# Out-of-table row numbers for the empty places of an edge list, and a bounds check on the gathers

**Profile.** One profiled execution on the slowest core, in us unless ns is written; L12 is line 12 of the kernel. 1 busy time (PEld: TensorE's weight loads), 2 busy tenths in 40 slices (PEclk: granted clock), 3 DMA queues, 4 the chain that ended last, 5 costly groups with the idle time before them and its releaser, 6 DMA issues. The chain is left out here.

```text
span 2869.5 us, 44288 instructions
## 1 busy us (share of the span) xinstructions
PE 2217.8 (77%) x9605; PEld 1412.0 (49%) x9605; DVE 2185.3 (76%) x7098; ACT 1348.6 (47%) x3211; POOL 1798.5 (63%) x1837
## 2 busy tenths in 40 slices
PE   7999766666777988888888668878887588878882
PEld 3555345433444544333333346656665466656661
DVE  8999678777765938888888837777778667777777
ACT  2777530000003445555555366666662556665653
POOL 1777377777771017777777157777774377777770
PEclk6999868888787999999999767888888778888886
DMA  2333233333333443333333144444442344444441
GB/s 82 88 83 92 83 94 105 105 105 105 105 104 101 153 137 103 103 103 103 104 103 104 54 145 131 137 138 130 138 131 60 108 131 139 131 138 130 138 113 45
DMA packets 157182, 315.74 MB, mean 110 GB/s; under 512 B 34429, under 2 KB 97129, under 8 KB 157033
## 3 DMA queue, kind: packets, MB, share of 16 engines
q0 software_dynamic: 84992, 221.88, 28.4%
q1 hardware_dynamic: 70272, 90.34, 9.3%
q10 hardware_dynamic: 1768, 1.83, 0.2%
HBM read 257.51 MB, written 56.23 MB: 109 GB/s over the span
## 5 line engine op out<-in xcount | busy, mean ns | idle before, releaser
L875 POOL DMA_INDIRECT a_rows<-feature_table,by_src_take x832 | 802.0, 964 | 474.7 <-issue 230.9
L1698 POOL DMA_INDIRECT p_rows<-node_table,by_dst_take x832 | 790.3, 950 | 370.7 <-issue 244.9
L931 PE MATMUL a_bank<-a_rows,a_hots 128*128 128x256 f32 x1664 | 586.6, 457 | 184.2 <-DMA a_rows<-feature_table,by_src_take 88.4
L1913 PE MATMUL p_bank<-p_rows,p_hots 128*128 128x272 f32 x1664 | 595.1, 499 | 74.1 <-DVE p_rows L1738 72.4
L1729 DVE TENSOR_TENSOR acc<-acc,p_bank 128x272 f32 x832 | 358.7, 431 | 247.0 <-issue 121.8
L931 PEld LDWEIGHTS a_bank<-a_rows,a_hots 128*128 128x128 f32 x1664 | 299.5, 214 | 433.8 <-issue 242.6
L1913 PEld LDWEIGHTS p_bank<-p_rows,p_hots 128*128 128x128 f32 x1664 | 366.5, 240 | 189.5 <-issue 81.6
L649 DVE TENSOR_TENSOR acc<-acc,a_bank 128x256 f32 x832 | 348.6, 419 | 89.3 <-PE a_bank L931 63.7
L626 DVE TENSOR_SCALAR a_hots<-col,by_src_local,weight 128x128 f32<-128x128 f32 x848 | 293.8, 348 | 96.0 <-issue 56.0
L1074 PE MATMUL f_py<-w_sb,f_ht 128*128 128x512 f32 (+1 forms) x800 | 322.9, 547 | 6.8 <-ACT f_ht L1042 6.8
L1738 DVE TENSOR_TENSOR p_rows<-p_rows,p_p_weights 128x512 f32<-128x512 f32 x416 | 277.1, 675 | 0.1
(11 more groups left out here) (409 smaller groups left out, 3367.4 us busy)
## 6 DMA issues: line engine op xcount, KB each, us to landing
feature_table<-f_y SPq DMA_DIRECT2D x50, 896.0 KB, 4.2
p_lists<-local_rows SPq DMA_DIRECT2D x52, 512.0 KB, 4.1
a_rows<-feature_table,by_src_take POOLq DMA_INDIRECT x832, 2.7
p_rows<-node_table,by_dst_take POOLq DMA_INDIRECT x832
node_table<-h SPq DMA_DIRECT2D x10, 660.0 KB, 3.4
w_sb<-in_L_gnn_conv_w SPq DMA_DIRECT2D x4, 896.0 KB, 8.9
sorted_codes<-code_i,dest POOLq DMA_INDIRECT x160
out<-x_sb SPq DMA_DIRECT2D x4, 640.0 KB
```

The costliest lines, as they stand in the source:

```text
L875: pool.indirect_dma_start(rows[:, c % RING, :], None, table, bass.IndirectOffsetOnAxis(ap=E.take[:, c:c + 1], axis=0)).then_inc(arrived[c ...
L931: pe.matmul(banks[u % len(banks)][:, 0:CH], hot[:, u % PAIR, :], rows[:, u, :], start=True, stop=True).then_inc(done, 1)
L1698: pool.indirect_dma_start(rows[:, c % SLOTS, 0:HROW], None, node_table, bass.IndirectOffsetOnAxis(ap=E.take[:, c:c + 1], axis=0)).then_inc ...
L1913: pe.matmul(banks[c % BANKS][:, 0:ACCW], hot[:, c % SLOTS, :], rows[:, c % SLOTS, :], start=True, stop=True).then_inc(summed, 1)
```

**Old kernel.**

| | us |
|---|---|
| median of 3 runs (2870.49 to 2875.58) | 2874.42 |
| time of the profiled execution | 2871.25 |
| its span in the profile | 2869.5 |
| PE busy | 2217.8 (77%) |
| DVE busy | 2185.3 (76%) |
| POOL busy | 1798.5 (63%) |
| ACT busy | 1348.6 (47%) |
| software DMA queue (the gathers), share of 16 engines | 28.4% |

**Reference program.**

```python
# twice: graph convolution, rows read by col = dst, summed by row = src and edge type
idx = row * 7 + etype
s = segment_sum(x[col], idx, num_segments=N * 7)
cnt = segment_sum(ones, idx, num_segments=N * 7)
h = (s / maximum(cnt, 1)[:, None]).reshape(N, 7 * 256) @ W

# twice: graph attention, rows read by src, summed by dst
h = (x @ W).reshape(n, heads, out_c)
e = leaky_relu(s[src] + d[dst], 0.2)
e = exp(e - segment_max(e, dst, n)[dst])
alpha = e / (segment_sum(e, dst, n)[dst] + 1e-16)
out = segment_sum(h[src] * alpha[:, :, None], dst, n)
```

**Change tried.** The empty places of chunk 48 and beyond carry the row number 131,072 in place of the partition's number; those of the first 48 chunks keep theirs. Both gathers are given the last row of their table as a bound, and an index beyond it makes no transfer and no error. In the decoding of a list one operation on 416 columns becomes two, on 48 and on 368.

```diff
+OUTSIDE = float(1 << 17)
...
     nobody = E.hi[:, 0:CHUNKS]
-    step(v.tensor_scalar(nobody, taken, 0.0, S.row[:, 0:1], ALU.is_equal, ALU.mult))
+    v.tensor_scalar(nobody[:, 0:SLOTS], taken[:, 0:SLOTS], 0.0, S.row[:, 0:1], ALU.is_equal, ALU.mult)
+    step(v.tensor_scalar(nobody[:, SLOTS:], taken[:, SLOTS:], 0.0, OUTSIDE, ALU.is_equal, ALU.mult))
     v.scalar_tensor_tensor(E.take[:, :], taken, -1.0, nobody, ALU.add, ALU.max)
...
                     pool.indirect_dma_start(rows[:, c % RING, :], None, table,
-                                            bass.IndirectOffsetOnAxis(ap=E.take[:, c:c + 1], axis=0)).then_inc(arrived[c % RING], 16)
+                                            bass.IndirectOffsetOnAxis(ap=E.take[:, c:c + 1], axis=0),
+                                            bounds_check=TYPES * TROWS - 1, oob_is_err=False).then_inc(arrived[c % RING], 16)
...
                     pool.indirect_dma_start(rows[:, c % SLOTS, 0:HROW], None, node_table,
-                                            bass.IndirectOffsetOnAxis(ap=E.take[:, c:c + 1], axis=0)).then_inc(landed[c // G16 % PARTS], 16)
+                                            bass.IndirectOffsetOnAxis(ap=E.take[:, c:c + 1], axis=0),
+                                            bounds_check=TROWS - 1, oob_is_err=False).then_inc(landed[c // G16 % PARTS], 16)
```

**Effect.** Run time went up by 2.6%.

| | before | after |
|---|---|---|
| median, us | 2875.0 | 2948.35 |
| lowest to highest, us | 2870.49 to 2879.94 | 2944.97 to 2952.13 |
| span of the profiled execution, us | 2869.5 | 2950.3 |

The changed kernel is slower: the ratio is 1.0255, with a 95% interval of 1.0234 to 1.0276, or 73 us by the medians.

A forecast was written before the change was run, and what follows sets the result against it. GpSimd's gather queue was taken to bound all four passes; 60 ns more for bound and comparison less 25 ns for skipped places, 35 ns x 1664 = 58 us, gave 2930 us, range 2825 to 3060 us.

The forecast's parts named there:

- GpSimd bounds the passes, so that each 10 ns of a gather is worth 17 us: All four passes: GpSimd's queue sets their length, about 416 x 1.25 = 520 us each; 10 ns a gather counts 1664 times.
- The transfers are not the limit: Gather transfers: they take 28% of the DMA engines' time, so dropping some by itself frees nothing on the path.
- A skipped place gives back part of its share of the gather, 25 ns a gather: Gathers on GpSimd: about 3050 skipped transfers a pass save at most part of 7.4 ns each, estimated 25 ns less.
- The bound and the comparison cost 60 ns a gather, likely with a register instruction in the gap: Each gather: passing the bound, likely a register instruction in the 0.30 us gap, and comparing 128 indices add 60 ns.
- The scatter shows that the form of an indirect DMA matters, with a gap of 0.74 us: Scatter on GpSimd: with 125 indices it is busy 1.20 us with a 0.74 us gap, so form matters.
- The net, 35 ns a gather or 58 us: All 1664 gathers: 60 ns more less 25 ns saved, 35 ns x 1664 = 58 us, all on the path.
- No slot would have to be waited for longer, and the split operation costs under 1 us: Gather slots and list decoding: no more waiting for consumers; the split operation runs twice and costs under 1 us.
- The strongest way to the other side: Gathers: free comparison and costless skipped places take off up to 90 us, some half kept: about 2825 us.
- A cost of leaving places out: Follow-up rival, gathers: GpSimd spends time leaving places out; without skipping, gathers return to 0.946 us, time to 2870 to 2885 us.
- a cost of the register instruction: Follow-up rival, GpSimd's queue: the cost sits in the per-gather register write; one a pass would save 50 to 75 us.
- A lower granted clock as the cause: Follow-up rival, whole program: a shared loss would move both gather kinds alike, or leave time near 2875 or 2948 us.

**Why the prediction was right, and which of its terms were not.**

The main cause: an indirect gather that is given a bound keeps GpSimd busy for 998 ns in place of 946, with or without indices beyond the bound, and GpSimd's queue sets the length of all four passes. 1664 gathers x 52 ns is 87 us by the medians. By the total busy time the gathers gained 79 us, since their mean rose by 43 ns in the convolution and 52 ns in the attention; the difference is almost all in the second convolution pass, where 7.7 us of unusually long gathers went away. The passes, from first gather to last, grew by 78.5 us of the 80.8 us by which the span grew, and the medians differ by 73 us. With the bound kept and all row numbers put back inside the table the kernel took 2947.56 us, the same as the 2948.35 us of the full change.

- **GpSimd bounds the passes, so that each 10 ns of a gather is worth 17 us: right.** Its waits for TensorE came to 31.7 us in the whole kernel before and 33.0 us after, and even these are mostly the 0.30 us that stand before every gather (98 waits before, 98 x 0.30 = 29 us). With the bound in the attention passes only, half the gathers, the kernel took 2913.28 us, about half the loss, and only those gathers went to 998 ns.
- **The transfers are not the limit: right.** The 28% that this was read from are one queue's mean over the whole span; in an attention pass the DMA engines were busy for 47 to 48% of the time. What shows it is the kernel in which 368 of the 416 gathers of each attention pass have only places beyond the table: the DMA traffic of such a pass fell from 124 to 39 GB/s, and the time was 2953.07 us.
- **A skipped place gives back part of its share of the gather, 25 ns a gather: wrong.** It gives back nothing. The gathers of wholly empty chunks take 0.99 to 1.00 us, and in the kernel with the emptied attention gathers the median is 998 ns. The queue has the same 84,992 packets with and without the skipping, because each skipped row is replaced by a transfer of 4 bytes, and 13.0 MB is all that goes. The Trainium skill, in "DMA: Bandwidth & Descriptors", section "SWDGE vs HWDGE vs iDMA", says that for DMAs issued by GpSimd a core of that engine runs code that computes the descriptors. By that, time on GpSimd need not follow the bytes moved, and the traces agree: 92.6 MB less than in the changed kernel, and the same 998 ns.
- **The bound and the comparison cost 60 ns a gather, likely with a register instruction in the gap: near in size, wrong in place.** No row gave the 60 ns, so that they lie near the measured 52 is luck. The instruction is there, 29 ns for each gather, but it adds nothing: GpSimd's queue runs it in the median 15.9 us ahead of its gather, the gap stays at 0.30 us, and the bounded kernel with the register written once a pass, 1660 writes fewer, took 2949.52 us. All of the cost, 52 ns, lies in the gather's own work.
- **The scatter shows that the form of an indirect DMA matters, with a gap of 0.74 us: wrong in the gap.** The 118.6 us of idle time before the 160 scatters hold one wait of 59.5 us before the first of them, as the line below shows (us, times, longest). Between scatters the gap is 0.30 us in nearly all cases, the same as between gathers. That a scatter is busy for 1.20 us stands.

```profile
POOL sorted_codes L1035 <- issue: 118.6, 160, 59.5
```

- **The net, 35 ns a gather or 58 us: too low.** Measured 73 us. The two misses pull apart, 60 estimated against 52 ns measured and 25 against 0, and the second is the larger.
- **No slot would have to be waited for longer, and the split operation costs under 1 us: right.** The one operation of 436 ns became two of 248 and 344 ns, twice in the kernel.

The strongest way to the other side, a free comparison and up to 90 us taken off by skipped places, fell in both halves: the bound costs 52 ns with nothing skipped, and skipped places save nothing. A cost of leaving places out and a cost of the register instruction fell too, each by a run that took that one thing away. A lower granted clock as the cause falls as well: its mean went from 0.849 to 0.827 of full speed, but the loss is in the gathers' own busy time, and it split by which gathers had the bound. What the 52 ns are inside GpSimd stays open: the comparison of 128 indices is my guess, and no run varied the number of indices.

**What to carry to other kernels.**

Look whether the queue that issues an indirect DMA or the transfers set the pace. Where gathers follow each other with a constant gap and the issuing engine hardly waits for a free slot, as here, fewer bytes bring nothing, and a guard on the gather is paid in full each time. By the same account the padding of a list is worth skipping only if whole gather instructions go away, and not if their places are made empty; no run here took gathers away. A filler row inside the table and a zero in the one-hot matrix cost less here than a bound. And before a run is taken as proof that an added instruction is free, count the instructions that ran: the register writes that no instruction read were not in the program at all.

**What the runs showed of the hardware that was not expected.**

- A register write of 29 ns for each gather costs nothing here: GpSimd's queue runs it some 12 gathers ahead (15.9 us in the median), and with 1660 of the 1664 writes gone the time was 2949.52 in place of 2948.35 us.
- A place whose index is beyond the bound still has a transfer of 4 bytes in place of its row. A gather of 128 rows takes the same time with all its places skipped as with none, 998 ns, and its packets still run through the queue as small ones: with most attention gathers emptied there are 59,558 packets under 512 bytes, where the changed kernel had 37,526.
- The form in which an index beyond the bound is an error costs 66 ns a gather over no bound, against 52 ns for the silent form, though no index was beyond it.
